# Per-tile feature buffers with direct look-up copies, two dedicated PSUM banks for row transposes, and Gram products in eight parts

**Profiler page.** How to read it: one execution, slowest core, us unless ns; L and a number is a source line. 1 busy time by engine, 2 the same in 40 slices (tenths; PEclk the granted TensorE clock), 3 DMA queues, 4 the chain that set the end, 5 groups by cost and what they waited for, 6 DMA issues and landing times.

```text
span 116.8 us, 3629 instructions
## 1 busy us (share of the span) xinstructions
PE 102.0 (87%) x1570; PEld 88.8 (76%) x1570; DVE 58.8 (50%) x135; ACT 59.6 (51%) x93; POOL 68.0 (58%) x73
## 2 busy tenths in 40 slices
PE   1999996999999999997978099996999997379993
PEld 1986864888888888876867089995889987379991
DVE  2059999587998998991047000443006403051022
ACT  2395978697777799447033902097027823031120
POOL 5047787777777777777777776777777600000000
PEclk9999999999999999999999967999999999955899
DMA  3999999987698871697221122131121110000000
GB/s 46 257 281 262 290 273 244 260 236 224 154 230 256 238 167 46 191 322 229 66 58 45 51 67 49 46 73 45 51 72 46 45 28 0 6 6 0 0 0 0
DMA packets 7069, 14.49 MB, mean 124 GB/s; under 512 B 1726, under 2 KB 2752, under 8 KB 7054
## 3 DMA queue, kind: packets, MB, share of 16 engines
q1 hardware_dynamic: 4778, 9.72, 31.7%
q0 software_dynamic: 2080, 4.23, 14.2%
q10 hardware_dynamic: 196, 0.32, 1.1%
HBM read 14.26 MB, written 0.00 MB: 122 GB/s over the span
## 4 chain that ended last, share of the span: by engine, by line
PE 65%; DMA 11%; DVE 7%; ACT 7%; issue 5%; POOL 3%; DVEq 0%; ACTq 0%; POOLq 0%
PE gram_ps L518 11%; PE h_full_ps L497 11%; PE h_full_ps L401 10%; PE h_full_ps L396 9%; PE h_ps L464 6%; DMA rows<-in_tbl,ids_sb 6%; DMA ids_sb<-in_ids_gathered 5%; PE h_full_ps L486 4%; ACT feats L659 4%; DVE one_hot L772 3%; POOL rows L335 3%; DVE table_low L788 3%; PE h_ps L348 2%; PE h_full_ps L415 2%; PE gram_ps L431 2%
## 5 line engine op out<-in xcount | busy, mean ns | idle before, releaser
L335 POOL DMA_INDIRECT rows<-in_tbl,ids_sb x48 | 51.1, 1066 | 18.7 <-issue 14.3
L772 DVE TENSOR_SCALAR one_hot<-lookup_ids,row_number 125x512 fp32r<-125x512 int32 x69 | 28.3, 480 | 0.0
L518 PE MATMUL gram_ps<-feats 128*32 128x27 f32 x1024 | 13.9, 199 | 8.2 <-ACT feats L232 4.3
L518 PEld LDWEIGHTS gram_ps<-feats 128*32 128x32 f32 x1024 | 11.8, 113 | 10.7 <-ACT feats L232 4.7
L401 PE MATMUL h_full_ps<-one_hot,table_low 125*128 125x512 f32 (+1 forms) x76 | 19.4, 380 | 0.3 <-DVE table_low L788 0.3
L396 PE MATMUL h_full_ps<-one_hot,table_high 125*128 125x512 f32 (+1 forms) x76 | 19.6, 382 | 0.0
L335 POOL DMA_INDIRECT rows<-in_pair,ids_sb x16 | 15.2, 950 | 4.9 <-issue 4.9
L821 DVE STREAM_TRANSPOSE gram_by_sample<-gram_ps 128x416 f32<-128x416 f32 (+1 forms) x8 | 4.6, 612 | 24.3 <-PE gram_ps L518 24.3
L401 PEld LDWEIGHTS h_full_ps<-one_hot,table_low 125*128 125x128 f32 x76 | 13.6, 188 | 3.4 <-DVE table_low L788 0.9
L396 PEld LDWEIGHTS h_full_ps<-one_hot,table_high 125*128 125x128 f32 x76 | 13.4, 189 | 2.5
L497 PE MATMUL h_full_ps<-pairs_t,w_pairs_sb 117*128 117x128 f32 x96 | 13.3, 294 | 0.0
(11 more groups left out here) (82 smaller groups left out, 103.3 us busy)
## 6 DMA issues: line engine op xcount, KB each, us to landing
table<-in_tbl SPq DMA_DIRECT2D x7, 448.0 KB
lookup_ids<-in_ids_looked_up SPq DMA_DIRECT2D x9, 256.0 KB, 6.4
table<-in_tbl SPq DMA_DIRECT2D x2, 560.0 KB
rows<-in_tbl,ids_sb POOLq DMA_INDIRECT x48, 4.7
w_pairs_sb<-in_w_pairs SPq DMA_DIRECT2D x1, 702.0 KB
w_sb<-in_W_top SPq DMA_DIRECT2D x1, 512.0 KB
w_dense_sb<-in_w_dense SPq DMA_DIRECT2D x1, 512.0 KB
table<-in_tbl SPq DMA_DIRECT2D x2, 224.0 KB
```

Of the source, the lines that this page charges most:

```text
L335: nc.gpsimd.indirect_dma_start(out=rows[t][:, slot, :], out_offset=None, in_=source, in_offset=bass.IndirectOffsetOnAxis(ap=ids_sb[:, ids_ ...
L518: last = nc.tensor.matmul(gram_ps[SLOTS * s:SLOTS * (s + 1), i, 0:FEATS], feats[:, i, s, :], feats[:, i, s, 0:FEATS], start=True, stop=Tru ...
L772: nc.vector.tensor_scalar(one_hot[j % 2][c][:, :], lookup_ids[0:LOOKUP_PARTS, j, :], row_number_column(row_number, j, c), None, ALU.is_equ ...
```

**Timings so far.**

| what | before |
|---|---|
| median of 3 runs (range) | 119.58 us (119.26 to 121.44) |
| the profiled execution: time, span | 118.62 us, 116.8 us |
| TensorE matmul busy | 102.0 us, 87% of the span |
| VectorE, ScalarE, GpSimd busy | 58.8, 59.6, 68.0 us |
| stretch 10 to 56 us: TensorE busy, granted clock, DMA share | 43.99 us of 46, 1.00, 0.85 |
| stretch 60 to 70 us: TensorE busy, granted clock | 6.23 us of 10, 0.91 |
| stretch 70 to 80 us | 9.50 us of 10, 0.92 |
| stretch 80 to 90 us | 9.39 us of 10, 1.00 |
| stretch 90 to 100 us | 9.29 us of 10, 1.00 |
| stretch 100 to 117 us | 12.36 us of 17, 0.80 |

**Computes.**

```python
e = jnp.stack([tbl_f[ids[:, f]] for f in range(26)], axis=1)      # 512 x 26 x 128
sd = jnp.einsum('bfd,bd->bf', e, dense)
ss = jnp.einsum('bfd,bgd->bfg', e, e)
z = jnp.concatenate([dense, sd, ss[:, iu, ju]], axis=1)           # upper triangle, 325 pairs
h = jnp.concatenate([z, dense], axis=1)                           # 607 columns
h = jnp.maximum(h @ W_top1 + b_top1, 0.0)                         # 512
h = jnp.maximum(h @ W_top2 + b_top2, 0.0)                         # 256
y = h @ W_top3
```

**Change tried.**

- `feats` gets a buffer for each tile. Each look-up result is copied straight from PSUM into its slot of all four, and so is the dense feature (after the sixth look-up); `resident` and its copies are gone.
- The rows of every tile are transposed into the same two PSUM banks in turn, each waiting for the copy out of the one before it; ScalarE copies even banks, VectorE odd ones. The banks of the Gram product are no longer used for rows.
- The Gram products of a tile are issued in eight parts; the row transposes of the next tile, the transposes of the pairs and the layers of the tile before lie between them. The first Gram part of a tile waits until the Gram result before it has been turned.
- The transposed pairs go to a bank of `h2_ps`, and ScalarE copies them alone for the first three tiles.
- The gathered tables' ids are loaded by the SyncE queue ahead of the tables, where GpSimd's queue loaded them; VectorE adds the offset to the last tile's ids after the second look-up, where it did so before its first one-hot.
- In SBUF: three row buffers for four tiles, the dense rows lie in the third until they are transposed, four id buffers for ten look-ups, `w2_sb` in a table buffer. The warm-up is 49 products of 37 columns, where it was 24 of 76.

```diff
-        rows = [sb(f"rows{t}", [128, GATHERS, DIM]) for t in range(TILES)]
-        dense_rows = sb("dense_rows", [128, TILES, DIM])
-        lookup_ids = sb("lookup_ids", [128, LOOKUPS, BATCH], i32)
+        rows = [sb(f"rows{t}", [128, GATHERS, DIM]) for t in range(ROW_BUFFERS)]
+        dense_rows = rows[2][:, 0:TILES, :]
+        lookup_ids = sb("lookup_ids", [128, ID_BUFFERS, BATCH], i32)
-        resident = sb("resident", [128, RESIDENT, BATCH])
-        feats = sb("feats", [128, GROUPS, QUAD, SLOTS])
+        dense_t = sb("dense_t", [128, BATCH])
+        feats = sb("feats", [128, TILES, GROUPS, QUAD, SLOTS])
...
-        bank_ps = [early_pairs_ps[0], early_pairs_ps[1], early_gram_ps[0], early_gram_ps[1]]
+        bank_ps = [pairs_ps[:, c, :].rearrange("p (n b) -> p n b", n=PER_BANK) for c in range(2)]
...
+        def copy_into_slot(engine_copy, slot, first_t, end_t, source):
+            return engine_copy(feats[:, first_t:end_t, :, :, slot], source.rearrange("p (t s i) -> p t i s", s=QUAD, i=GROUPS))
...
+            sp.dma_start(ids_sb[:, :], ids_gathered).then_inc(ids_loaded, 16)
...
-            nc.gpsimd.dma_start(ids_sb[:, :], ids_gathered).then_inc(ids_loaded, 16)
...
             def transpose_bank(t, bank):
-                if t == 0 and bank == 2:
-                    pe.wait_ge(dense_copied, 1)
-                if bank in (2, 3) and 0 < t < LAST:
-                    pe.wait_ge(gram_turned, t * 2)
+                copied = act_bank_copied if bank % 2 == 0 else dve_bank_copied
+                if t > 0 or bank > 1:
+                    pe.wait_ge(copied, 2 * t + bank // 2)
                 pe.wait_ge(gathered[t][bank], 16 * len(slots_of(bank)))
...
             def gram(t, part):
+                if t > 0 and part == 0:
+                    pe.wait_ge(gram_turned, 2 * t)
...
-            gram_beside_first_layer(1)
-            transpose_bank(2, 0)
-            transpose_bank(2, 1)
-            second_layer(0)
-            transpose_bank(2, 2)
-            transpose_bank(2, 3)
-            turn_pairs(1)
...
+            for t in range(1, LAST):
+                features_in_place(t)
+                gram(t, 0)
+                gram(t, 1)
+                if t + 1 < LAST:
+                    transpose_bank(t + 1, 0)
+                else:
+                    score(t - 2)
+                gram(t, 2)
+                turn_pairs(t - 1)
+                first_layer_of_dense(t - 1, 0)
+                first_layer_of_dense(t - 1, 1)
+                gram(t, 3)
+                first_layer_of_pairs(t - 1, 0)
+                gram(t, 4)
+                if t + 1 < LAST:
+                    transpose_bank(t + 1, 1)
+                else:
+                    transpose_last_tile(0)
+                gram(t, 5)
+                first_layer_of_pairs(t - 1, 1)
+                gram(t, 6)
+                if t + 1 < LAST:
+                    transpose_bank(t + 1, 2)
+                gram(t, 7)
+                second_layer(t - 1)
+                if t + 1 < LAST:
+                    transpose_bank(t + 1, 3)
+                else:
+                    transpose_last_tile(1)
...
-                nc.scalar.copy(resident[:, 1 + j, 0:columns], lookup_ps[j % 2][:, 0:columns]
-                               ).then_inc(lookup_copied, 1)
+                copy_into_slot(nc.scalar.copy, GATHERS + 1 + j, first_t, end_t,
+                               lookup_ps[j % 2][:, first_t * TILE:end_t * TILE]).then_inc(lookup_copied, 1)
...
-            def place_resident(t, slots):
-                if t > 0:
-                    act.wait_ge(gram_computed, t)
-                act.wait_ge(lookup_copied, LOOKUPS - 1 if t == 0 else LOOKUPS + 1)
-                nc.scalar.copy(by_slot(GATHERS, slots), samples_apart(resident[:, 0:slots, tile_columns(t)])
-                               ).then_inc(resident_placed, 1)
...
-            dve.wait_ge(ids_loaded, 16)
-            nc.vector.tensor_scalar(ids_sb[HALF:TILE, LAST * GATHERS:TILES * GATHERS],
-                                    ids_sb[HALF:TILE, LAST * GATHERS:TILES * GATHERS], float(FIRST_ROWS), None,
-                                    ALU.add).then_inc(ids_moved, 1)
             dve.wait_ge(row_number_set, 1)
             dve.wait_ge(ones_set, 1)
             set_one_hot(0)
...
+                if j == 1:
+                    dve.wait_ge(ids_loaded, 16)
+                    nc.vector.tensor_scalar(ids_sb[HALF:TILE, LAST * GATHERS:LAST * GATHERS + TABLE_PAIRS],
...
-            for t in range(LAST - 1):
-                turn_gram(t)
...
-                copy_transposed_bank(t + 1, 1)
-                pack_pairs(t)
-                copy_transposed_bank(t + 1, 2)
...
+            copy_transposed_bank(1, 1)
+            copy_transposed_bank(1, 3)
+            turn_gram(0)
+            pack_pairs(0)
...
+            copy_transposed_bank(2, 1)
+            rectify_first(0)
+            turn_gram(1)
+            pack_pairs(1)
+            copy_transposed_bank(2, 3)
```

More of the change, by code:

```diff
@@ L51 @@
 HALF_GROUPS = GROUPS // 2
[L52 to L58, removed]
+ROW_BUFFERS = 3
+ID_BUFFERS = 4
+LAST_TILE = ([[(k, k) for k in range(first, min(first + PER_BANK, TABLE_PAIRS))] for first in (0, PER_BANK)]
+             + [[(k, TABLE_PAIRS + len(SINGLES) + k) for k in range(first, min(first + PER_BANK, TABLE_PAIRS))]
+                for first in (0, PER_BANK)])
+LAST_TILE[1] += [(TABLE_PAIRS + n, TABLE_PAIRS + n) for n in range(len(SINGLES))]
+LAST_GATHERS = sum(len(bank) for bank in LAST_TILE)
+ID_COLUMNS = LAST * GATHERS + LAST_GATHERS
+GRAM_PARTS = 8
+assert ROW_BANKS == len(LAST_TILE) == 4
+assert LAST_GATHERS <= GATHERS
 TABLE_BUFFERS = 3
@@ L327, in _ @@
             pool.wait_ge(ids_loaded, 16)
-            for t in range(TILES):
-                if t == LAST:
-                    pool.wait_ge(ids_moved, 1)
+            for t in range(LAST):
+                if t == 2:
+                    pool.wait_ge(dense_transposed, 1)
                 for bank in range(ROW_BANKS):
@@ L333, in _ @@
                         ids_column = t * GATHERS + slot
-                        source = table_pairs[slot % TABLE_PAIRS] if t == LAST else gathered_tables[slot]
                         nc.gpsimd.indirect_dma_start(
-                            out=rows[t][:, slot, :], out_offset=None, in_=source,
+                            out=rows[t][:, slot, :], out_offset=None, in_=gathered_tables[slot],
                             in_offset=bass.IndirectOffsetOnAxis(ap=ids_sb[:, ids_column:ids_column + 1], axis=0),
                         ).then_inc(gathered[t][bank], 16)
+            pool.wait_ge(ids_moved, 1)
+            pool.wait_ge(bank_transposed, ROW_BANKS)
+            for n, bank in enumerate(LAST_TILE):
+                for source, row in bank:
+                    ids_column = LAST * GATHERS + row
+                    nc.gpsimd.indirect_dma_start(
+                        out=rows[LAST % ROW_BUFFERS][:, row, :], out_offset=None, in_=joined_tables[source],
+                        in_offset=bass.IndirectOffsetOnAxis(ap=ids_sb[:, ids_column:ids_column + 1], axis=0),
+                    ).then_inc(gathered[LAST][n], 16)
         @block.tensor
@@ L463, in second_layer @@
                         for k in range(half * H1, (half + 1) * H1):
-                            last = nc.tensor.matmul(second_ps[c], w2_sb[:, k, c * 128:(c + 1) * 128], h1_t[:, k, :],
-                                                    start=(k == 0), stop=(k == J1 - 1))
-                        if half == 1:
+                            last = nc.tensor.matmul(second_ps[t][c], w2_sb[:, k, c * 128:(c + 1) * 128], h1_t[:, k, :],
+                                                    start=(k == 0 and (c == 0 or t == LAST)), stop=(k == J1 - 1),
+                                                    skip_group_check=True)
+                        if half == 1 and (t == LAST or c == J2 - 1):
                             last.then_inc(h2_computed, 1)
             def score(t):
-                for c, rectified in enumerate((act_h2_rectified, dve_h2_rectified)):
-                    pe.wait_ge(rectified, t + 1)
+                for c in range(J2):
+                    if c == 1 and t == LAST:
+                        pe.wait_ge(dve_h2_rectified, 1)
+                    else:
+                        pe.wait_ge(act_h2_rectified, t + 1)
                     last = nc.tensor.matmul(score_ps[t], w3_sb[:, c:c + 1], h2_t[t % 2][:, c, :], start=(c == 0),
@@ L486, in first_layer_of_dense, with first_layer_of_pairs @@
                     nc.tensor.matmul(h1_ps[:, j // H1, j % H1, :], w_dense2_sb[:, 0, j * 128:(j + 1) * 128],
-                                     resident[:, 0, tile_columns(t)], start=(j % H1 == 0), stop=False,
+                                     dense_t[:, tile_columns(t)], start=(j % H1 == 0), stop=False,
                                      skip_group_check=True)
[L490 to L493, removed]
+            def first_layer_of_pairs(t, half):
```

(123 more changed lines are left out.)

295 lines of the change are left out of this document (106 added, 189 removed).

**Forecast.** It took TensorE (busy 43.99 of 46 us in the look-ups) as the bound, the chain of gathers as second. Terms: 4.3 - 1.8 + 1 + 0.8 + 0.7 = 5.0 us less, likeliest 114.4 us, in 8 of 10 cases 110.5 to 118.0.

**After the run.** Change in run time: -7.9%.

The changed kernel takes 110.98 us (median of 4, 109.58 to 112.04); the kernel before took 119.5 us beside it (median of 4, 119.26 to 121.44). By the medians that is about 8.5 us less. The ratio is 0.921, with a 95% interval of 0.912 to 0.931.

The account below looks back on a forecast made before the run.

Parts of the forecast that it names:

- the tail: End of the kernel: the same layers, the 2.52 us gap and the 3.78 us second layer; forecast to stay.
- a gap of 2.52 us: In the tail, ahead of the second layer: no engine explains it; whether it comes again was left open.
- some 3 us more: In the tail: the extra gain if the 2.52 us gap goes; it widened the range downwards.
- placing copies: Before tiles 1 and 2: TensorE waits 3.26 and 1.09 us for ScalarE's copies; direct copies save 4.3 us.
- 1 us of low clock behind the longer wait: After the 3.26 us wait before tile 1: the clock should not fall to 0.91, worth about 1 us.
- new hand-over waits: Between tiles: waits for the turned Gram result and a row bank's copy, 0.6 us at each of three, 1.8 us back.
- The overlap of row transposes with Gram parts: In the tiles' Gram work, behind the look-ups: overlapping the two saves another 0.8 us.
- The early ids: At the start: ids lead the SyncE queue; first gather about 3 us sooner, 0.7 us gained through earlier one-hots.
- a wait for the last rows: At the last row transposes: with the old gather start, TensorE's gain would soon end in this wait; no size given.
- one-hots that start sooner: In the look-ups: VectorE's first one-hots start 1 us sooner, of which 0.7 us reaches the end.

**Why the prediction was right and wrong.**

The direction was right. Forecast were 114.4 us, 5.0 us less; measured were 110.98, 8.5 us less.

**The main cause, which the prediction left out of its sum.** It said that the tail stays, that whether a gap of 2.52 us in the last tile's Gram products comes again could not be told, and that if it went "some 3 us more" would be gained. The sum counted nothing for it. It went, and with it the low clock behind it. From the last half tile's Gram products to the end the kernel before took 15.99 us and the changed one 10.61, with the same 203 matmul records: 5.4 of the 8.3 us gained behind the look-ups. Of these 2.5 are the gap; the other 2.9 are work that ran at the low clock after it. TensorE stood still for 2.5 us, its granted clock fell from 1.00 to 0.50 (2.4 to 1.2 GHz), and the 16 matmul records of the second layer took 3.78 us instead of 2.05. This is the step that failed: the tail was taken as unchanged and the gap at nothing, as a thing of its own that the change does not bear on, though the kernel's own stream of instructions sets it.

What its removal is worth alone is less. The kernel before with nothing but the new warm-up also took 10.6 us there, but lost 2.3 us ahead of it, 1.7 of them with a longer stretch at the low clock behind the wait before tile 1, which it still has: 3.1 us net in its trace, 117.08 us in all. So "some 3 us" was near for the gap alone. In the changed kernel that wait is gone, and nothing was given back.

What the gap was: TensorE waiting for instructions. In the six microseconds around it one single DMA packet moved, 16 KB of instructions, as TensorE stopped. In the traces of all eight kernels, eleven stops of TensorE behind the look-ups have no releaser and no copy to explain them, and each ended 1.2 to 1.5 us after such a packet had ended. When the placing copies of the kernel before were shortened, the gap came 2.5 us earlier but between the same two matmul records, the 106th and 107th of a run of 128. When nothing but the warm-up was changed, from 24 products to 49, the run went through without a stop, and the stretch to the end took 10.6 us. The changed kernel with the old warm-up had no gap either; which of its other parts does this was not tested. The Trainium skill, "Runtime: NRT & Kernel Launch", section "Instruction fetch mechanics", says that instructions are refilled in blocks of 16 KiB and that crossing into a new block is mostly hidden. The packet's size agrees; by that rule the gap would have been near nothing, and it measured 2.52 us, so the measurement decides. What stays open is why this one packet started so late, 0.1 us before TensorE stopped, where those of the nine short stops (0.2 to 0.8 us) started 1.4 us or more before. The position in the stream is not all of it: a short stop moved by exactly the 50 records that the new warm-up adds, while the long one did not move but went.

**The placing copies: right, a little high.** The prediction took 4.3 us of waiting for ScalarE's placing copies away, and 1 us of low clock behind the longer wait. With nothing but these copies cut to one slot of 11 (so that look-up features were left out), the two waits fell by 2.9 us, no low clock followed, and the stretch from the first Gram product on shrank by 4.5 us. The time was 115.16 us, in runs from 112.06 to 117.94.

**The new hand-over waits: right in size, not in kind.** Forecast were 0.6 us at each of three, for Gram results being turned and a copy behind the packing of pairs; measured were 0.83 us before tiles 2 and 3 and next to nothing before tile 1. The 0.83 us are VectorE's copy of the last row transposes (0.69 us), which starts right behind them and not behind the packing.

**The overlap of row transposes with Gram parts: wrong.** It was to save 0.8 us. The kernel before with its four banks and four parts, but with short placing copies (look-up features left out), the new warm-up and the early ids, took 41.59 us from the first Gram product to the last half tile's, and the changed kernel 41.61. The new order gave nothing net that could be seen there. With these terms, the placing copies, the clock, the hand-overs and the overlap, the prediction came to 4.3 us; measured ahead of the last half tile's Gram products were 2.9.

**The early ids: too small, and at the wrong place.** The first gather was to start 3 us sooner; it started 1.4 us sooner. The prediction used it against a wait for the last rows, and counted only 0.7 us from one-hots that start sooner. But even with the ids back on GpSimd's queue the changed kernel did not wait for the last rows. It waited at the front: it took 113.07 us, its first row transposes waited 2.93 us instead of 1.92, and its first Gram product came 1.25 us later. So this part carries 1 to 2 us in the changed kernel; in the kernel before, added to short copies and the new warm-up, it gave 0.7 us, which is within the noise.

In sum: about 5.4 us from the gap and its clock and 2.9 net from the placing copies less the new waits make the 8.3 us behind the look-ups; with 1 to 2 us from the earlier ids, that is 1 to 2 us more than was measured in all. Told by edits of the kernel before, the new warm-up alone gave 3.1 us of that stretch, the short copies alone 4.5 and both 7.8. What took the rest back, ahead of the first Gram product, was not shown: that product comes at 54.8 to 55.5 us in the three traces with the old warm-up and at 55.7 to 57.8 in the five with the new one, three of which also have a stretch of low clock near 20 us. Each kernel was traced once, and its executions differ: the mean granted clock of the kernel before lay between 0.93 and 0.985, and it took 118.3 us at 0.956 as at 0.985. So the split into microseconds is that of these traces; that the gap and the low clock went is also borne out by the other three runs of the changed kernel, all at 1.00.

**What to carry to other kernels.**

A gap on the engine that bounds the kernel, which no engine and no data transfer explains, is worth a look at the DMA view of just that stretch. If the instruction queue moves a packet there, as here, the gap may hang on the instruction count ahead of it, and a change of a few products in the warm-up may take it away or bring it. Price such a gap, or any long wait of TensorE, with the work behind it that will run at the low clock; here that was more than the gap itself (2.9 us behind 2.5). And when several things are changed at once, put them into the old kernel one after the other: the most visible part of this change, its interleaving, carried nothing net that could be seen.

**What was not expected of the hardware.**

- An instruction block can stop TensorE for 2.2 to 2.5 us (seen in two kernels at the same record), and small stops of 0.2 to 0.8 us come at other blocks. In all eleven cases TensorE went on 1.2 to 1.5 us after the 16 KB packet had ended.
- The same wait of 3.26 us was followed by low clock of very different length, in one trace of each: the mean granted clock of the next 7.5 us was 0.77 in the kernel before and 0.54 in the one with the new warm-up, where it ate part of what the missing gap had given. The wait of 1.11 us at the same place was followed by none.
- A ScalarE copy of 128x512 out of PSUM takes 1.13 us where each number goes to a slot 32 apart, against a median of 0.59 us into a contiguous row. In nine look-ups that is 5 us more of ScalarE, off TensorE's path as far as the trace shows.
